# Mask and row maximum of the masked scores in one VectorE instruction per head

## The chip, the cores and the metric

One NeuronCore of a Trainium2 chip runs the whole program in one launch. The metric is the time of one execution on the device in microseconds (us), given as the median of several runs. Five engines work side by side, each through its own queue in order, and meet through semaphores: TensorE (PE in the profile; its weight loads are PEld), VectorE (DVE), ScalarE (ACT), GpSimd (POOL) and SyncE (SP), which here only starts transfers.

## The reference

The program takes x, 8 sequences of 128 rows of 256 features, through four layers. The first mixes in a small memory. The second and fourth ("one" and "three" in the kernel) are cross-attention to a context of 128 rows, with 16 heads of 64 features, each followed by a feed-forward part. The third has causal self-attention ("self", 16 heads of 16), cross-attention without a mask ("cross", 16 heads of 8) and a feed-forward part with two experts ("mlp"). What matters here is the softmax of the masked layers:

```python
sim = jnp.einsum('bhid,bhjd->bhij', q, k)
neg_inf = jnp.finfo(sim.dtype).min
sim = jnp.where(media_mask[:, None, None, :], sim, neg_inf)
attn = jax.nn.softmax(sim, axis=-1)
out = jnp.einsum('bhij,bhjd->bhid', attn, v)
...
mask = jnp.tril(jnp.ones((q.shape[-2], k.shape[-2]), dtype=bool))
scores = jnp.where(mask, scores, jnp.finfo(jnp.float32).min)
p = jax.nn.softmax(scores.astype(jnp.float32), axis=-1).astype(q.dtype)
```

## The kernel before, in words

The 8 sequences move through the layers staggered, three at a time. Each piece of work is a step, such as `soft.one:03` (softmax of unit 3, sequence 0, block "one"), and a table of words, `ORDER`, written out by hand, gives the order of all steps. Every engine walks the same table and issues its own part of each step, so each engine's queue has a fixed order and waits at its head until its semaphores allow it to go on. The digits behind a slash in the table name the PSUM bank (one of 8, each 128 x 512 fp32) into which a step's matmuls write. A bank has two semaphores, `psum_full` and `psum_emptied`; the matmuls of the next step that uses the bank wait for the second.

Scores are made in units of four heads: one bank holds 128 rows by 4 x 128 columns. For a unit of a masked block (`MASKED_BLOCKS`: "self", "one", "three"), four engines act in turn:

- TensorE fills the bank (L752 for "one" and "three", L759 for "self").
- VectorE adds the mask in one 128 x 512 instruction and writes the sum to `probs` in SBUF, one of four buffers (L1176). That empties the bank. A second instruction, which waits for the first, takes the negated maximum of each head's 128 columns (L1179) and raises `minus_max_ready`.
- ScalarE waits for that and runs four exponentials of 128 x 128 in place, each with its row sum (L1014). In the trace such an exponential is an ACTIVATE and an ACTIVATION_READ_ACCUMULATOR.
- For "one" and "three", VectorE inverts the sums (L1188) and GpSimd scales the unit (L681); then TensorE transposes it (L783).

The core of the VectorE part:

```python
scores.empty(nc.vector.tensor_tensor(unit[:], scores.bank(key)[:].rearrange("p (g n) -> p g n", g=GROUP),
                                     mask.unsqueeze(1).to_broadcast([P, GROUP, P]), ALU.add), key)
scores.wait_emptied(dve, key)
nc.vector.tensor_reduce(minus_max[:, b, h:h + g], unit[:], AX.X, ALU.max, negate=True).then_inc(s_max, 1)
```

There are 96 masked units (384 heads): 4 units for each of 8 sequences in each of 3 blocks. The blocks "cross" and "fuse" have no mask; their maximum is taken straight from the bank (L1181) and their exponentials read the bank (L1023).

Other VectorE work between the units, which the prediction speaks of: the normalised rows of a layer (L1111, L1113), the sum of the rotary embedding (L1250), products on a bank of 128 columns (L1228), the gated feed-forward products of the experts (L1314, and L1317 on partitions 64 to 127 alone), and copies of banks (L498).

Of the kernel before, what the change touches and what calls it, by code (L numbers as in the profile page):

```python
# [9 lines left out]
ALU = mybir.AluOpType  # L10
ACT = mybir.ActivationFunctionType
# [37 lines left out]

PAIRED = ("one", "self", "cross", "three")  # L50
CHUNKS = {"one": 4, "self": 2, "cross": 1, "three": 4}
WIDE = ("one", "three")
MASKED_BLOCKS = ("self", "one", "three")

# [192 lines left out]
def build(nc, a, out):  # L247
    STEPS = steps()
    with ExitStack() as ctx:
# [116 lines left out]


        names = ("fuse",) + PAIRED
        unit_no, turn_no, block_no, inv_no, shared_no, norm_no, xn_no, roped_no, gu_no, masked_no = {}, {}, {}, {}, {}, {}, {}, {}, {}, {}
        def units_at_once(block):  # L370

            return UNITS if block in ("self", "cross") else 2
# [1 line left out]
        for kind, block, q, i in STEPS:  # L374
            banks = BANKS[kind, block, q, i]
            if kind == "scores":
                if block == "fuse":
                    scores.plan(banks[0], (block, q, 0))
                else:
                    n = units_at_once(block)  # L380
                    for e in range(n):
                        scores.plan(banks[e], (block, q, n * i + e))
            elif kind == "soft":
                unit_no[block, q, i] = len(unit_no)
                if block in MASKED_BLOCKS:
                    masked_no[block, q, i] = len(masked_no)
                if (block, q) not in block_no:
                    block_no[block, q] = (len(names) * slot(block, q) + names.index(block))
            elif kind == "turn":
                turn_no[block, q, i] = len(turn_no)  # L390
                attended.plan(banks[0], ("turn", block, q, i))
            elif kind == "values":
                attended.plan(banks[0], ("values", block, q, i))
            elif kind == "inv":
                inv_no[block, q, i] = len(inv_no)
                if block in WIDE:
                    shared_no[block, q, i] = len(shared_no)
            elif kind == "xn":
                if block != "fuse":
                    xn_no[block, q] = len(xn_no)  # L400
            elif kind in ("rows", "gather"):
                pass
            else:
                products.plan(banks[0], (kind, block, q, i))
                if (kind, i) == ("qkv", 0):
                    roped_no[q] = len(roped_no)
                if kind == "gu":
                    gu_no[q, i] = len(gu_no)
            if (kind, block) in STATISTICS:
                norm_no[STATISTICS[kind, block], q] = len(norm_no)  # L410
# [573 lines left out]
        def _(act):  # L984
# [11 lines left out]
            for kind, block, q, i in STEPS:  # L996
                s = slot(block, q)
                if kind == "mem":

                    key = (kind, block, q, 0)  # L1000
                    products.wait_full(act, key)
                    bank = products.bank(key)
                    nc.scalar.activation(memT[s], bank[:, 0:D].rearrange("p (c n) -> p c n", c=DC), ACT.Copy, scale=D ** -0.5)
                    products.empty(nc.scalar.activation(mem[s], bank[:, D:2 * D], ACT.Copy), key)

                elif kind == "soft":
                    key = (block, q, i)
                    n = unit_no[key]
                    act.wait_ge(s_max, n + 1)
                    if block in MASKED_BLOCKS:  # L1010

                        b, h, unit = block_no[block, q], GROUP * i, probs[n % RING]
                        for j in range(GROUP):
                            last = nc.scalar.activation(unit[:, j, :], unit[:, j, :], ACT.Exp, bias=minus_max[:, b, h + j:h + j + 1],  # L1014
                                                        accum_out=total[:, b, h + j:h + j + 1])
                        last.then_inc(s_masked, 1)
                        continue
                    before = turn_before(key)
                    if before is not None:
                        attended.wait_full(act, before)  # L1020
                    b, h = block_no[block, q], GROUP * i
                    for j in range(1 if block == "fuse" else GROUP):
                        last = nc.scalar.activation(probs[n % RING][:, j, :], scores.bank(key)[:, j * P:(j + 1) * P], ACT.Exp,  # L1023
                                                    bias=minus_max[:, b, h + j:h + j + 1], accum_out=total[:, b, h + j:h + j + 1])
                    scores.empty(last, key)

                elif kind == "mcT":
                    key = (kind, block, q, 0)
                    products.wait_full(act, key)
                    products.empty(nc.scalar.activation(contextT[s], products.bank(key)[:, 0:D].rearrange("p (c n) -> p c n", c=DC),  # L1030
                                                        ACT.Copy), key)

                elif kind == "gate":

                    key = (kind, block, q, 0)
                    products.wait_full(act, key)
                    products.empty(nc.scalar.activation(gate_tanh[s], products.bank(key)[:, 0:D], ACT.Tanh, scale=0.5), key)
                    if ("gate", block, q, i) == first["gate", None]:
                        act.wait_ge(s_gates, 16)
                        nc.scalar.activation(tanh_gates[:], gates[:], ACT.Tanh).then_inc(s_tanh_gates, 1)  # L1040

                elif COPIED_BY.get((kind, block, q, i)) == "s":
                    copy_out(act, kind, block, q, i)

                elif kind == "ff1":
                    key = (kind, block, q, i)
                    products.wait_full(act, key)
                    products.empty(nc.scalar.activation(hidden[s][:, 4 * i:4 * i + 4, :], products.bank(key)[:].rearrange("p (c n) -> p c n", c=4),
                                                        ACT.Gelu), key)

                elif kind == "gu":
                    key = (kind, block, q, i)
                    products.wait_full(act, key)
                    n = min(2, FFULL - 2 * i) * P
                    ins = nc.scalar.activation(bin_hidden[s][:, 2 * i * P:2 * i * P + n], products.bank(key)[:, 0:n], ACT.Silu)
                    if i == 2:

                        ins = nc.scalar.activation(bin_hidden[s][64:P, FFULL * P:], products.bank(key)[0:64, P:2 * P], ACT.Silu)
                    ins.then_inc(s_silu, 1)
                    if i == 2 and q + 2 < len(BINS):  # L1060

                        e = slice(EXPERT[q + 2], EXPERT[q + 2] + 1) if q + 2 in EXPERT else None
                        if e is None:
                            act.wait_ge(s_place, 2)
                            e = bass.ds(act.value_load(which[0:1, q + 2:q + 3], min_val=0, max_val=1), 1)
                        act.dma_start(expert_gu[q % 2][:].rearrange("p c n -> p (c n)"),
                                      a["expert_gu"][e].rearrange("o p n -> (o p) n")).then_inc(s_expert_gu[q % 2], 16)

        @block_.vector
        def _(dve):  # L1070
# [44 lines left out]
            for kind, block, q, i in STEPS:  # L1115
# [49 lines left out]
                elif kind == "soft":  # L1165
# [4 lines left out]
                    if block in MASKED_BLOCKS:  # L1170
                        before = turn_before(key)
                        if before is not None:
                            attended.wait_full(dve, before)
                        unit = probs[unit_no[key] % RING]
                        mask = causal[:] if block == "self" else keep[:, q * P:(q + 1) * P]
                        scores.empty(nc.vector.tensor_tensor(unit[:], scores.bank(key)[:].rearrange("p (g n) -> p g n", g=GROUP),  # L1176
                                                             mask.unsqueeze(1).to_broadcast([P, GROUP, P]), ALU.add), key)
                        scores.wait_emptied(dve, key)
                        nc.vector.tensor_reduce(minus_max[:, b, h:h + g], unit[:], AX.X, ALU.max, negate=True).then_inc(s_max, 1)  # L1179
                        continue  # L1180
                    nc.vector.tensor_reduce(minus_max[:, b, h:h + g], scores.bank(key)[:, 0:g * P].rearrange("p (h k) -> p h k", h=g),  # L1181
                                            AX.X, ALU.max, negate=True).then_inc(s_max, 1)
# [213 lines left out]
```

## Time and profile before

| | |
|---|---|
| median of 3 runs | 659.57 us (659.01 to 659.85) |
| profiled execution: its time / its span | 659.39 us / 657.6 us |
| TensorE busy | 644.4 us (98%) |
| VectorE busy | 418.8 us (64%) |
| ScalarE busy | 429.0 us (65%) |
| GpSimd busy | 125.4 us (19%) |
| granted TensorE clock | 1.000 throughout |

The span runs from the first to the last instruction; the profiled execution's own time is 1.8 us longer. The chain of waits is the work that ended last, followed back from the last instruction: at each step to what released it, or to the instruction ahead of it on the same engine.

### The profile page before, as it was taken

The page shows a single profiled execution, that of the slowest core. Times are in us where ns is not written, and L with a number is a line of the kernel's source. Part 1 is how long each engine was busy: PE and PEld are TensorE (multiplying, and loading weights), DVE is VectorE, ACT ScalarE, POOL GpSimd, SP SyncE. Part 2 cuts the span into 40 slices and gives each one's busy share as a digit, 9 for nine tenths or more (in the row PEclk, how much of TensorE's full clock was granted, in tenths as well). Part 3 has the DMA queues.
Part 4 walks back from the last instruction along what each step waited for, and adds up shares of the span by engine and source line. Part 5 has one row for each costly group of instructions (what it writes and reads, how often), then busy time and mean ns, then how long its engine had stood idle before and what let it go on. Part 6 is the DMA issues. An engine that isn't in the chain of part 4 may idle for free.

```text
span 657.6 us, 14252 instructions
## 1 busy us (share of the span) xinstructions
PE 644.4 (98%) x5292; PEld 548.7 (83%) x5292; DVE 418.8 (64%) x1035; ACT 429.0 (65%) x1469; POOL 125.4 (19%) x168
## 2 busy tenths in 40 slices
PE   7899999999999999999999999999999999999998
PEld 5788968677889778678989789789998998989897
DVE  1786488888775577887763578657654364635630
ACT  4477747797673878788684377657865563774941
POOL 3132300001330300001330000124213031222410
DMA  8970000000000000002623643530322000000000
GB/s 287 411 285 2 1 0 2 16 26 25 11 1 1 2 1 17 9 17 57 238 72 117 238 153 119 206 121 23 132 89 73 1 25 25 2 16 18 1 1 25
DMA packets 16197, 47.18 MB, mean 72 GB/s; under 512 B 2049, under 2 KB 11265, under 8 KB 13569
## 3 DMA queue, kind: packets, MB, share of 16 engines
q1 hardware_dynamic: 13056, 31.75, 13.5%
q10 hardware_dynamic: 2304, 12.42, 5.2%
q0 software_dynamic: 768, 2.10, 1.0%
q8 instruction: 44, 0.72, 0.5%
q14 instruction: 25, 0.20, 0.1%
HBM read 41.54 MB, written 4.72 MB: 70 GB/s over the span
## 4 chain that ended last, share of the span: by engine, by line
PE 79%; ACT 11%; DVE 6%; DMA 2%; SPq 1%; issue 1%; POOL 1%; DVEq 0%; ACTq 0%
PE psum L948 17%; PE psum L885 15%; ACT probs L1014 7%; PE psum L959 7%; PE psum L783 6%; PE psum L898 6%; PE psum L968 4%; PE psum L752 4%; PE psum L806 3%; PE psum L863 3%; PE psum L860 3%; PE psum L873 2%; PE psum L814 2%; PE psum L850 2%; DMA vals<-in_causal_rope 2%; PE psum L759 1%
## 5 line engine op out<-in xcount | busy, mean ns | idle before, releaser
L1014 ACT ACTIVATE probs<-probs,minus_max 128x128 f32<-128x128 f32 x384 | 148.8, 392 | 32.8 <-DVE minus_max L1179 32.7
L674 POOL TENSOR_TENSOR rstd<-var_eps,minus_half 128x1 f32<-128x1 f32 x66 | 37.6, 570 | 348.5 <-DVE var_eps L1093 348.5
L681 POOL TENSOR_TENSOR probs<-probs,inv_total 128x512 f32<-128x512 f32 x64 | 66.1, 1041 | 109.0 <-DVE inv_total L1188 108.9
L783 PE MATMUL psum<-table,probs 128*128 128x128 f32 x520 | 72.5, 274 | 1.0 <-ACT probs L1014 0.7
L1014 ACT ACTIVATION_READ_ACCUMULATOR probs<-probs,minus_max 128x1 f32 x384 | 73.0, 190 | 0.0
L783 PEld LDWEIGHTS psum<-table,probs 128*128 128x128 f32 x520 | 59.5, 141 | 12.7 <-issue 10.3
L1179 DVE TENSOR_REDUCE minus_max<-probs 128x4 f32<-128x512 f32 x96 | 65.9, 686 | 3.3
L493 ACT ACTIVATE probsT<-psum 128x512 f32<-128x512 f32 (+1 forms) x95 | 52.3, 588 | 21.3 <-PE psum L783 19.9
L885 PEld LDWEIGHTS psum<-xnT,w_q 128*128 128x128 f32 x512 | 59.6, 192 | 3.0 <-issue 2.4
L885 PE MATMUL psum<-xnT,w_q 128*128 128x128 f32 x512 | 61.3, 275 | 0.1
L885 PE MATMUL psum<-xnT,w_ff 128*128 128x128 f32 x512 | 60.8, 276 | 0.0
L885 PEld LDWEIGHTS psum<-xnT,w_ff 128*128 128x128 f32 x512 | 59.0, 192 | 1.8 <-issue 1.4
L948 PE MATMUL psum<-w_o,queries 128*128 128x256 f32 x256 | 58.0, 379 | 0.2 <-ACT queries L493 0.2
L948 PE MATMUL psum<-w_ff,keys 128*128 128x256 f32 x256 | 57.7, 380 | 0.0
L1023 ACT ACTIVATE probs<-psum,minus_max 128x128 f32<-128x128 f32 x136 | 48.1, 393 | 11.3 <-DVE minus_max L1181 11.2
L948 PEld LDWEIGHTS psum<-w_ff,keys 128*128 128x128 f32 x256 | 48.0, 190 | 7.8 <-issue 1.6
L948 PEld LDWEIGHTS psum<-w_o,queries 128*128 128x128 f32 x256 | 47.8, 190 | 7.7 <-issue 1.8
L959 PE MATMUL psum<-bin_xnT,expert_gu 128*128 128x128 f32 x440 | 53.3, 275 | 0.0
L959 PEld LDWEIGHTS psum<-bin_xnT,expert_gu 128*128 128x128 f32 x440 | 51.3, 192 | 1.0 <-issue 0.9
L1176 DVE TENSOR_TENSOR probs<-psum,keep 128x512 f32<-128x512 f32 x64 | 43.6, 681 | 13.4 <-PE psum L752 11.4
L493 ACT ACTIVATE queries<-psum 128x512 f32<-128x512 f32 (+2 forms) x57 | 29.7, 530 | 31.9 <-PE psum L885 15.4
L1289 DVE SCALAR_TENSOR_TENSOR x<-psum,tanh_gates,x 128x256 f32<-128x256 f32 x32 | 15.3, 479 | 53.0 <-PE psum L948 53.0
(182 smaller groups left out, 1128.0 us busy)
## 6 DMA issues: line engine op xcount, KB each, us to landing
expert_gu<-in_expert_gu ACTq DMA_DIRECT2D x8, 1408.0 KB, 6.1
expert_down<-in_expert_down SPq DMA_DIRECT2D x10, 768.0 KB, 4.2
expert_gu<-in_expert_gu SPq DMA_DIRECT2D x2, 1408.0 KB, 16.1
w_ff<-in_one SPq DMA_DIRECT2D x2, 1024.0 KB, 14.8
w_ff<-in_three SPq DMA_DIRECT2D x2, 1024.0 KB, 6.0
bin_x<-rows_in SPq DMA_DIRECT2D x10, 128.0 KB, 2.3
rows_out<-bin_x SPq DMA_DIRECT2D x10, 128.0 KB, 1.7
w_kv<-in_one_kv SPq DMA_DIRECT2D x1, 1024.0 KB, 7.8
```

Source lines behind the costliest of these rows:

```text
L493: return nc.scalar.activation(out, in_, ACT.Copy, scale=scale)
L674: nc.gpsimd.tensor_tensor(rstd[:, n:n + 1], var_eps[:, n:n + 1], minus_half[:], ALU.pow).then_inc(s_rstd, 1)
L681: nc.gpsimd.tensor_tensor(unit[:], unit[:], inv_total[:, b, h:h + GROUP].unsqueeze(2).to_broadcast([P, GROUP, P]), ALU.mult).then_inc(s_sh ...
L783: last = nc.tensor.transpose(attended.bank(key)[:, j * P:(j + 1) * P], probs[b][:, j, :], ident[:])
L885: last = mm(bank[:, j * P:(j + 1) * P], w[name][:, c, t * P:(t + 1) * P], xnT[s][:, c, 0, :], start=(c == 0), stop=(c == DC - 1))
L898: last = mm(bank[:, 0:n], xnT[s][:, c, v, :], w[name][:, c, c0:c0 + n], start=(k == 0), stop=(k == 3))
L948: last = mm(bank[:, 0:width], lhs[t], weight[:, t, :], start=(t == 0), stop=(t == n - 1))
L959: last = mm(bank[:, j * P:(j + 1) * P], expert_gu[q % 2][:, c, t * P:(t + 1) * P], bin_xnT[s][:, c, :], start=(c == 0), stop=(c == DC - 1))
L1014: last = nc.scalar.activation(unit[:, j, :], unit[:, j, :], ACT.Exp, bias=minus_max[:, b, h + j:h + j + 1], accum_out=total[:, b, h + j:h ...
L1023: last = nc.scalar.activation(probs[n % RING][:, j, :], scores.bank(key)[:, j * P:(j + 1) * P], ACT.Exp, bias=minus_max[:, b, h + j:h + j ...
L1176: scores.empty(nc.vector.tensor_tensor(unit[:], scores.bank(key)[:].rearrange("p (g n) -> p g n", g=GROUP), mask.unsqueeze(1).to_broadcast ...
L1179: nc.vector.tensor_reduce(minus_max[:, b, h:h + g], unit[:], AX.X, ALU.max, negate=True).then_inc(s_max, 1)
```

## The change

For each head of a masked unit, one instruction (`tensor_tensor_reduce`) adds the mask to 128 columns of the bank, multiplies the sum by -1, writes it to `probs`, and keeps the minimum of what it wrote; a start value of 3.0e38 stands for "nothing yet". The minimum of the negated scores is the negated maximum, so `minus_max` holds what it held. The exponential takes the scale -1 to undo the sign. The wait between the two old instructions is gone. The bank is released, and ScalarE let go, by one semaphore step behind the unit's last instruction; `minus_max_ready` stays for the unmasked blocks alone, with its own count.

```diff
@@ PAIRED
+LARGEST = 3.0e38
@@ ScalarE, step "soft"
-                    act.wait_ge(s_max, n + 1)
                     if block in MASKED_BLOCKS:
+                        scores.wait_emptied(act, key)
                         b, h, unit = block_no[block, q], GROUP * i, probs[n % RING]
                         for j in range(GROUP):
-                            last = nc.scalar.activation(unit[:, j, :], unit[:, j, :], ACT.Exp, bias=minus_max[:, b, h + j:h + j + 1],
+                            last = nc.scalar.activation(unit[:, j, :], unit[:, j, :], ACT.Exp, scale=-1.0, bias=minus_max[:, b, h + j:h + j + 1],
                                                         accum_out=total[:, b, h + j:h + j + 1])
                         last.then_inc(s_masked, 1)
                         continue
+                    act.wait_ge(s_max, max_no[key] + 1)
@@ VectorE, step "soft"
-                        scores.empty(nc.vector.tensor_tensor(unit[:], scores.bank(key)[:].rearrange("p (g n) -> p g n", g=GROUP),
-                                                             mask.unsqueeze(1).to_broadcast([P, GROUP, P]), ALU.add), key)
-                        scores.wait_emptied(dve, key)
-                        nc.vector.tensor_reduce(minus_max[:, b, h:h + g], unit[:], AX.X, ALU.max, negate=True).then_inc(s_max, 1)
+                        for j in range(GROUP):
+                            ins = nc.vector.tensor_tensor_reduce(
+                                out=unit[:, j, :], in0=scores.bank(key)[:, j * P:(j + 1) * P], in1=mask, scale=-1.0, scalar=LARGEST,
+                                op0=ALU.add, op1=ALU.min, accum_out=minus_max[:, b, h + j:h + j + 1])
+                        scores.empty(ins, key)
                         continue
```

On VectorE the first masked unit of the program (block "one", bank 3, buffer `probs3`), with the row ahead of it and the next unit, stands before as

```order
61 L1157 CAST which<-which_f 128x10 [waits vector_done]
62 L1176 TENSOR_TENSOR probs3<-psum3,keep 128x512 [waits psum_full3]
63 L1179 TENSOR_REDUCE minus_max<-probs3 128x4 [waits psum_emptied3]
64 L1176 TENSOR_TENSOR probs0<-psum0,keep 128x512 [waits psum_full0]
65 L1179 TENSOR_REDUCE minus_max<-probs0 128x4 [waits psum_emptied0]
```

and with the change as

```order
61 L1161 CAST which<-which_f 128x10 [waits vector_done]
62 L1181 ISA probs3,minus_max<-psum3,keep 128x128 [waits psum_full3]
63 L1181 ISA minus_max 128x1
64 L1181 ISA probs3,minus_max<-psum3,keep 128x128
65 L1181 ISA minus_max 128x1
66 L1181 ISA probs3,minus_max<-psum3,keep 128x128
67 L1181 ISA minus_max 128x1
68 L1181 ISA probs3,minus_max<-psum3,keep 128x128
69 L1181 ISA minus_max 128x1
70 L1181 ISA probs0,minus_max<-psum0,keep 128x128 [waits psum_full0]
```

So the one instruction per head in the source is two on the engine: the streaming one, and one that reads the accumulator out into `minus_max`. A unit is eight instructions in place of two, with a wait at the first alone. All of them cover the same 128 partitions.

On ScalarE the first unit's exponentials stand before as

```order
46 L1014 ACTIVATE probs3,total<-probs3,minus_max 128x128 [waits minus_max_ready]
47 L1014 ACTIVATE probs3,total<-probs3,minus_max 128x128 x3
48 L1014 ACTIVATE probs0,total<-probs0,minus_max 128x128 [waits minus_max_ready]
```

and with the change as

```order
46 L1017 ACTIVATE probs3,total<-probs3,minus_max 128x128 [waits psum_emptied3]
47 L1017 ACTIVATE probs3,total<-probs3,minus_max 128x128 x3
48 L1017 ACTIVATE probs0,total<-probs0,minus_max 128x128 [waits psum_emptied0]
```

Number and place are the same; what is waited for is the release of the bank. TensorE, GpSimd and SyncE issue the same instructions in the same order.

## Rows read from the trace of the kernel before

**Rows 1.** The page's first part: busy us (share of the span) and instructions.

```profile
PE 644.4 (98%) x5292; PEld 548.7 (83%) x5292; DVE 418.8 (64%) x1035; ACT 429.0 (65%) x1469; POOL 125.4 (19%) x168
```

**Rows 2.** The waits, all engines: who waited for whom: us, times, longest.

```profile
ACT probs L1014 <- DVE minus_max L1179: 32.7, 30, 3.3
```

**Rows 3.** The waits of PE alone, same columns.

```profile
PE psum L873 <- DVE heads L1111: 1.8, 3, 0.7
...
PE psum L783 <- ACT probs L1014: 0.7, 2, 0.4
...
PE psum L907 <- DVE heads L1250: 0.5, 1, 0.5
...
PE psum L873 <- DVE heads L1113: 0.3, 1, 0.3
```

**Rows 4.** The chain of waits: start us, us, what; its VectorE pieces on masked units.

```profile
36.96 0.70 DVE probs L1176
...
37.69 0.70 DVE minus_max L1179
...
45.49 0.69 DVE probs L1176
...
104.33 0.70 DVE probs L1176
...
130.98 0.61 DVE probs L1176
...
273.02 0.64 DVE probs L1176
...
327.94 0.70 DVE probs L1176
...
459.52 0.61 DVE probs L1176
```

**Rows 5.** Timeline around the first masked unit: start us, us, engine line op.

```profile
36.96 0.69 DVE L1176 TENSOR_TENSOR probs<-psum,keep 128x512 f32<-128x512 f32 x1 [0.26 <-PE psum L752]
...
37.69 0.69 DVE L1179 TENSOR_REDUCE minus_max<-probs 128x4 f32<-128x512 f32 x1
...
38.29 0.68 DVE L1176 TENSOR_TENSOR probs<-psum,keep 128x512 f32<-128x512 f32 x1
38.41 0.40 ACT L1014 ACTIVATE probs<-probs,minus_max 128x128 f32<-128x128 f32 x1 [1.70 <-DVE minus_max L1179]
38.72 0.19 ACT L1014 ACTIVATION_READ_ACCUMULATOR probs<-probs,minus_max 128x1 f32 x1
38.81 0.39 ACT L1014 ACTIVATE probs<-probs,minus_max 128x128 f32<-128x128 f32 x1
```

**Rows 6.** Timeline of VectorE at 318 us: a 64-partition instruction, then 128 columns.

```profile
318.24 0.29 DVE L1317 TENSOR_TENSOR bin_hidden<-psum,bin_hidden 64x128 f32<-64x128 f32 x1
318.56 0.29 DVE L1228 TENSOR_TENSOR queries<-psum,heads 128x128 f32<-128x128 f32 x1
318.77 0.17 DVE L1188 RECIPROCAL inv_total<-total 128x4 f32<-128x4 f32 x1
318.85 0.66 DVE L1176 TENSOR_TENSOR probs<-psum,keep 128x512 f32<-128x512 f32 x1
```

**Rows 7.** Groups by line and shape, VectorE: busy us, mean ns.

```profile
L1093 DVE TENSOR_SCALAR var_eps<-square 128x1 f32<-128x1 f32 x34 | 5.2, 154 | 1.2
```

**Rows 8.** The line L1176: who waited for it (none is named).

```profile
who waited for it (us, times):
busy tenths in 40 slices 0021011010011021100110011001200010101200
```

**Rows 9.** Timeline around 135 us, VectorE's last unit of four, then PEld.

```profile
135.05 0.68 DVE L1176 TENSOR_TENSOR probs<-psum,causal 128x512 f32<-128x512 f32 x1
...
135.88 0.63 PEld L725 LDWEIGHTS psum<-ctxT_rest,w_mem 128*128 128x128 f32 x4
```

**Rows 10.** Busy time by stretch (PE, PEld, DVE, ACT, POOL): VectorE's fullest.

```profile
104.00:140.00 36.00, 34.48 (x298) 25.44 (x293) 31.28 (x72) 29.38 (x120) 2.83 (x4) 1.00 0.06 16
```

More of the change, by code:

```diff
@@ L368, in build @@
         names = ("fuse",) + PAIRED
-        unit_no, turn_no, block_no, inv_no, shared_no, norm_no, xn_no, roped_no, gu_no, masked_no = {}, {}, {}, {}, {}, {}, {}, {}, {}, {}
+        unit_no, turn_no, block_no, inv_no, shared_no, norm_no, xn_no, roped_no, gu_no, masked_no, max_no = {}, {}, {}, {}, {}, {}, {}, {}, {}, {}, {}
         def units_at_once(block):
@@ L386, in build @@
                     masked_no[block, q, i] = len(masked_no)
+                else:
+                    max_no[block, q, i] = len(max_no)
                 if (block, q) not in block_no:
```

## The prediction

> **What bounds the kernel now.** I read the page's first part, then the waits, the chain of waits, and the timeline at the masked units. TensorE is busy for 644.4 of 657.6 us [rows 1]: what the other engines save is worth something only where TensorE stands still, and 13.2 us of that is all there is, the first loads included. VectorE, the engine that the change touches, is busy for 64%, so its time as such is not what ends the program. What counts is lateness. ScalarE waits 30 times, 32.7 us in all, for the row maximum of a masked unit [rows 2], the largest wait that the change can reach. Little of it arrives at TensorE: of its own waits, two are put down to the masked exponentials (0.7 us), and five to VectorE instructions that stand in its queue among the masked units (three for L1111, one each for L1113 and L1250, 2.6 us together) [rows 3]. The chain of waits runs through the mask addition of seven of the 96 masked units, at 37.0, 45.5, 104.3, 131.0, 273.0, 327.9 and 459.5 us [rows 4]. At these seven a shorter unit can shorten the program.
>
> **What a unit costs now.** At the first, the mask addition starts at 36.96 us and the maximum at 37.69, 0.73 later, since it waits for the first to end; the next unit starts at 38.29, 0.60 behind that [rows 5]. So a unit takes 1.33 us of VectorE's queue. ScalarE starts at 38.41, 1.45 us after the unit began, 0.03 after the maximum ended.
>
> **What it costs with the change.** Eight instructions without a wait between them. The trace has no such pair, so I build it from the nearest rows.
> - The streaming part: 128 columns from a bank, with a second operand from SBUF. L1228 is that, less the minimum: it is 0.29 us long, and the next instruction starts 0.21 us after it started, before it has ended [rows 6]. I take 0.21.
> - The read of the accumulator writes one column. VectorE's single-column instructions are 0.154 us long [rows 7], and the instruction behind such a small one (L1188) starts 0.08 after it [rows 6]. ScalarE has the same kind of pair: its accumulator read starts 0.31 after an exponential of 0.40 us, so before that has ended, and the next exponential 0.09 behind the read [rows 5]. I take 0.08; the two engines agree.
> - A head is then 0.29 us, a unit 4 x 0.29 = 1.16, which is 0.17 less than 1.33. The last read ends 3 x 0.29 + 0.21 + 0.16 = 1.24 after the unit's start, and ScalarE starts 0.03 later, at 1.27 in place of 1.45: 0.18 sooner.
>
> The ends of this price: with 0.20 for the streaming part and 0.07 for the read, both the least that overlapping rows leave room for, a head is 0.27 and ScalarE starts about 0.25 sooner. The other end is a pair whose parts don't overlap; that is the rival below, since it turns the sign.
>
> **The sum.** Seven units on the chain times 0.18 us is 1.3 us. To this come the five waits of TensorE for a VectorE instruction in the queue: each gains 0.17 per masked unit that stands ahead of it without a pause. I count one unit for three of the five, 0.5 us. Together 1.8 us. The profiled execution took 659.39 us, so 657.6; the median of the runs stands 0.18 us above that execution, so the forecast for the median is 659.57 - 1.8 = **657.8 us**. VectorE as a whole loses about 96 x 0.17 = 16 us of busy time, nearly all of it off the path.
>
> **What I cost at nothing.** The bank is released 1.24 us after a unit's start in place of 0.69 (the end of the mask addition), 0.55 later. No engine is named as waiting for L1176 [rows 8], so today the release is covered. The narrowest place that I found is at 135 us, where four units of "self" follow each other: the last releases its bank at 135.05 + 0.68 = 135.73, and TensorE starts to load for that bank's next step (L725) at 135.88, 0.15 later [rows 9]. There the three units ahead bring the fourth forward by 3 x 0.17 = 0.5 us, which cancels the later release; without that cover the place would cost 0.55 - 0.15 = 0.4 us, once. The exponential's scale of -1 is a constant in an instruction that is issued anyway. ScalarE's new wait takes the place of the old one at the same spot in its queue, and nothing is queued behind it that was not before. GpSimd's and SyncE's queues are not passed by anything; GpSimd gets its units at most earlier.
>
> **Rivals.**
>
> *Hidden behind the next longest path (same).* Seven links become 0.18 shorter, but beside each runs another path that may be almost as long: ScalarE's own queue of exponentials, or TensorE's work of other sequences. Just behind the unit at 131.0 us ScalarE is 29.4 us busy in a stretch of 36 [rows 10]. For this speaks that TensorE's waits are so short: 0.7 us over two places [rows 3] leaves 0.35 for each, hardly twice the saving. Against it, that the chain does pass through these units. If half of the gain is lost: -0.9 us, 658.7.
>
> *The accumulator read is held (slower).* One mechanism: the read, or the instruction behind it, starts only when the one ahead has ended. The place is between the two instructions of each head. The trace shows the price of a hold once: L1228 starts 0.32 us after L1317, which is 0.29 long and works on 64 partitions only [rows 6]. With a hold behind the streaming part alone a head is 0.32 + 0.08 = 0.40, a unit 1.60, and ScalarE starts 3 x 0.40 + 0.32 + 0.16 + 0.03 = 1.71 after the unit's start, 0.26 later than today. The break-even is a head of 0.33 for the queue and 0.35 for ScalarE's start. On the seven chain units that is +1.8 us; if all 30 waits of ScalarE pass it on, +7.8; the middle of these is about +4.8, 664.4 us. With holds on both sides a head comes to some 0.50, ScalarE starts 0.6 later, and the 30 waits give +18, 677 us. The queue would not be full even then in its fullest stretch at the smaller price (31.3 of 36 us, and 8 units at 0.27 more make 33.5 [rows 10]), so it is lateness that would cost, not VectorE's capacity. Against it: all eight instructions cover the same 128 partitions, and ScalarE's pair overlaps [rows 5]. For it: an accumulator has to be complete before it can be read, and no row shows VectorE do that.
>
> The Trainium skill has a rule that speaks against the change: "VectorE: DVE Perf Modes", section "The DRAIN you can't avoid", says that after every VectorE instruction the pipeline must empty before the next one starts, and the page's rules for authors conclude that one should keep the number of instructions low. By that rule each instruction costs its whole length: as an estimate from this case's lengths, a unit would be 4 x (0.29 + 0.154) = 1.78 us against 2 x 0.69 = 1.38 now, and with 30 waits of 0.4 us the time some 12 us longer, about 671. This trace doesn't agree for instructions without a wait between them: 0.21 from start to start behind 0.29 of length [rows 6]. The same page, in its section on two Vector instructions with no wait between them, lists an accumulator read as an instruction of its own that is held only where the starting quadrant of an operand changes, which is not so here; no row of this case shows it.
>
> *It doesn't do what it says.* "One instruction per head" is two on the engine, and the sum counts both. That the sums and signs are as described can be read from the code, so I give this no chance of its own.
>
> **How the numbers follow.** The forecast, a head near 0.29 with most of the chain's gain arriving: 0.62. The gain half hidden, or a head of 0.31 to 0.34 that gives it back: 0.20. A held pair: 0.18. A measurement of this kernel can tell about 0.2%, 1.3 us, from no change, so faster means below 658.25 and slower above 660.9. The forecast's own range is 656.6 (0.25 sooner on seven places and three in the queue, 2.5 us, and 0.4 for the spread of the runs) to 658.3. The range for 8 in 10 takes in the hidden case and its spread and the break-even, up to 660.6, and leaves the held pair out.
>
> **What would show it.** In the profile after: L1181 as two groups of 384 each, near 0.29 and 0.16 us, with starts about 0.29 apart from head to head (0.40 or more would be the hold); VectorE busy near 403 us; ScalarE's wait for the maximum down from 32.7 us to about 27 (30 x 0.18 less); an exponential 1.27 us behind its unit's start in place of 1.45; still no engine that waits long for a bank that L1181 releases. TensorE's busy share up a little. I am wrong in the mechanism if the starts are 0.29 apart and the time has not fallen, and in the price if they are 0.33 or more apart.

## The result, and the profile after

The changed kernel takes **656.19 us** (median of 9 runs, 655.99 to 658.53) against 659.57 us before (9 runs): a ratio of 0.995, 95% interval 0.9936 to 0.9963. That is 3.4 us faster, by more than the 0.2% that a measurement of this kernel can tell. A second series on another occasion gave 656.31 against 659.55, ratio 0.9949 (0.9933 to 0.9964). The forecast was 657.8 us with a range from 656.6: the direction was right, the gain nearly twice as large as forecast, and the measured time lies 0.4 us below the range.

The profiled execution took 655.99 us, its span is 654.2 us. The first part of its page (busy us, share of the span, instructions), and the chain of waits by engine:

```profile
PE 642.9 (98%) x5292; PEld 549.1 (84%) x5292; DVE 380.0 (58%) x1611; ACT 429.4 (66%) x1469; POOL 125.5 (19%) x168
...
PE 86%; ACT 7%; DVE 4%; DMA 2%; SPq 1%; issue 1%; POOL 0%; DVEq 0%
```

VectorE lost 38.8 us of busy time [rows 1], TensorE did the same 5,292 matmuls, and the span became 3.4 us shorter. So nine tenths of what VectorE saved was worth nothing to the program, as was to be expected of an engine off the path. The chain now runs through TensorE for 86% of the span, where it was 79%.

The groups of the new line, by shape (columns: busy us, mean ns of one | idle before):

```profile
L1181 DVE CUSTOM_DVE_ANT_0 probs<-psum,keep 128x128 f32<-128x128 f32 x256 | 57.5, 286 | 14.9 <-PE psum L755 11.6
```

With the 128 on the causal mask these are 384 instructions of 0.286 us. Behind each stands a read of the accumulator, 384 of 0.083 us. What matters is not their length but when the next begins. The timeline at the first masked unit, VectorE and ScalarE:

```profile
36.72 0.29 DVE L1181 CUSTOM_DVE_ANT_0 probs<-psum,keep 128x128 f32<-128x128 f32 x1 [0.26 <-PE psum L755]
36.94 0.08 DVE L1181 DVE_READ_ACCUMULATOR2_ANT minus_max<- 128x1 f32 x1
36.94 0.29 DVE L1181 CUSTOM_DVE_ANT_0 probs<-psum,keep 128x128 f32<-128x128 f32 x1
...
37.15 0.29 DVE L1181 CUSTOM_DVE_ANT_0 probs<-psum,keep 128x128 f32<-128x128 f32 x1
...
37.57 0.08 DVE L1181 DVE_READ_ACCUMULATOR2_ANT minus_max<- 128x1 f32 x1
37.66 0.29 DVE L1181 CUSTOM_DVE_ANT_0 probs<-psum,keep 128x128 f32<-128x128 f32 x1
37.69 0.40 ACT L1017 ACTIVATE probs<-probs,minus_max 128x128 f32<-128x128 f32 x1 [1.21 <-DVE minus_max L1181]
```

The reader is to see that the read of the first head and the second head's instruction have the same start, 36.94. **The read takes no time of the queue.** Head follows head every 0.21 us, the streaming time alone. ScalarE starts 37.69 - 36.72 = 0.97 us after the unit's start, where it was 1.45 [rows 5]: 0.48 us sooner, and not 0.18 as forecast. The next unit starts 0.94 us after the first, 0.85 where nothing comes between, in place of 1.33.

The waits that answer to [rows 2] and [rows 3] (us in total, times, longest):

```profile
ACT probs L1017 <- DVE minus_max L1181: 22.7, 22, 2.8
```

and on TensorE's side:

```profile
PE psum L876 <- DVE heads L1115: 1.3, 2, 0.7
...
PE psum L786 <- ACT probs L1017: 0.5, 2, 0.3
PE psum L910 <- DVE heads L1255: 0.5, 1, 0.5
```

ScalarE waits 10 us less, 22 times in place of 30. TensorE's named waits hardly changed: one of the three for the line that is now L1115 is gone. TensorE's standstill by the page, span less busy time, fell by 1.9 us only, from 13.2 to 11.3; the other 1.5 us went out of its busy time (644.4 to 642.9), although the matmuls are the same. So short pauses lie inside what the page counts as busy, and the view of waits doesn't name them. One of them stands at 70 us in the table below: in the kernel before, TensorE's L783 starts at 70.14, some 0.14 us behind the end of GpSimd's product (L681), but the timeline has TensorE busy with L873 up to 70.13.

**Where the 3.4 us arise.** TensorE works in the same order in both kernels, so the nth weight load of one trace is the nth of the other. I took the difference of their start times all along. It is constant except at some dozen places, and these are where time was won. Of the 3.40 us, 0.24 come before the first masked unit (it starts at 36.72 in place of 36.96), in the first loads, and have nothing to do with the change; this start differs from 36.47 to 37.48 us between the profiled executions below. So in what follows I take the span less the start of the first masked unit: 657.6 - 36.96 = 620.64 before, 654.2 - 36.72 = 617.48 after, a gain of **3.16 us**. (Spans are printed to 0.1 us, so such gains are good to some 0.1 us.) It arises so (us in the time of the kernel before; the other columns belong to experiments below):

| place | after | seven only | other 89 | pad of 396 | pad of 590 |
|---|---|---|---|---|---|
| 49 to 55 | -0.35 | -0.36 | 0 | -0.35 | -0.15 |
| 70 | -0.20 | 0 | -0.20 | -0.20 | 0 |
| 101 to 117 | -0.19 | -0.14 | -0.06 | -0.19 | +0.60 |
| 129 to 150 | -0.58 | -0.48 | +0.06 | -0.58 | +0.01 |
| 259 to 292 | -0.15 | +0.08 | 0 | -0.27 | +0.16 |
| 319 | -0.24 | 0 | -0.23 | -0.16 | -0.14 |
| 338 to 342 | -0.48 | -0.47 | 0 | -0.48 | -0.64 |
| 390 to 433 | -0.27 | 0 | -0.27 | -0.34 | -0.08 |
| 462 | -0.44 | -0.40 | -0.06 | 0 | +0.19 |
| 567 | 0 | 0 | 0 | 0 | +0.81 |
| 584 to 623 | -0.25 | 0 | -0.19 | -0.21 | +0.03 |

(Steps under 0.06 us are left out, so the columns add up to within 0.1 us of the spans.) The seven units of [rows 4] stand ahead of the places at 55, 117, 138, 277, 342 and 462. Together these gave some 2.1 us in the changed kernel, of which the two at 342 and 462, and the one at 138, gave the whole of their 0.44 to 0.48 us. The others gave less, because another path was right behind. The chain of waits shows that at the first stretch; before, it runs over ScalarE's exponentials (start us, us, what):

```profile
38.41 3.19 ACT probs L1014 x16
43.09 1.54 ACT probs L1014 x8
46.93 1.65 ACT probs L1014 x8
```

After, the same stretch of the chain is TensorE's alone, so a still earlier start of ScalarE wins nothing there:

```profile
37.59 1.98 PE psum L888 x16
40.43 1.78 PE psum L888 x16
42.21 1.99 PE psum L755 x32
45.48 2.02 PE psum L888 x16
```

### The profile page after: what moved, and what is told of

It is laid out like the page before. It is cut to its first block, busy times and chain, and to the rows that moved or that the text cites. A ratio compares the mean times of both kernels' runs of the same rounds, so it can differ in the third digit from the quotient of the medians.

```text
span 654.2 us, 14828 instructions
## 1 busy us (share of the span) xinstructions
PE 642.9 (98%) x5292; PEld 549.1 (84%) x5292; DVE 380.0 (58%) x1611; ACT 429.4 (66%) x1469; POOL 125.5 (19%) x168
## 4 chain that ended last, share of the span: by engine, by line
PE 86%; ACT 7%; DVE 4%; DMA 2%; SPq 1%; issue 1%; POOL 0%; DVEq 0%
PE psum L951 18%; PE psum L888 17%; PE psum L962 8%; PE psum L786 7%; PE psum L901 6%; PE psum L755 5%; PE psum L809 4%; ACT probs L1017 4%; PE psum L971 4%; PE psum L866 3%; PE psum L863 3%; PE psum L876 2%; PE psum L817 2%; PE psum L853 2%; DMA vals<-in_causal_rope 2%; ACT probs L1027 1%
## 5 line engine op out<-in xcount | busy, mean ns | idle before, releaser
L1017 ACT ACTIVATE probs<-probs,minus_max 128x128 f32<-128x128 f32 x384 | 148.6, 393 | 23.2 <-DVE minus_max L1181 22.7
L1181 DVE CUSTOM_DVE_ANT_0 probs<-psum,keep 128x128 f32<-128x128 f32 x256 | 57.5, 286 | 14.9 <-PE psum L755 11.6
L888 PEld LDWEIGHTS psum<-xnT,w_q 128*128 128x128 f32 x512 | 59.6, 192 | 3.0 <-issue 2.4
L888 PE MATMUL psum<-xnT,w_q 128*128 128x128 f32 x512 | 61.3, 275 | 0.1
L888 PE MATMUL psum<-xnT,w_ff 128*128 128x128 f32 x512 | 60.8, 276 | 0.0
L888 PEld LDWEIGHTS psum<-xnT,w_ff 128*128 128x128 f32 x512 | 59.1, 192 | 1.6 <-issue 1.2
L1052 ACT ACTIVATE keys<-psum 128x512 f32<-128x512 f32 x32 | 18.9, 597 | 24.7 <-PE psum L888 24.4
```

What stands on the lines that cost most here:

```text
L888: last = mm(bank[:, j * P:(j + 1) * P], w[name][:, c, t * P:(t + 1) * P], xnT[s][:, c, 0, :], start=(c == 0), stop=(c == DC - 1))
L1181: ins = nc.vector.tensor_tensor_reduce(out=unit[:, j, :], in0=scores.bank(key)[:, j * P:(j + 1) * P], in1=mask, scale=-1.0, scalar=LARGEST ...
```

## The experiments

Three theories stood at the start. **A**: the gain is ScalarE's earlier start, at the seven units of the chain alone (7 x 0.48 = 3.4). **B**: it is VectorE's shorter queue, 0.48 us at each of the 96 units, wherever somebody waits for that queue. **C**: the table above read as it stands, 2.0 us at the seven and 1.1 us elsewhere, mostly by ScalarE's start. Every kernel was measured against the kernel before on the same chip, which took 659.26 to 659.55 us there. All but the last column of this table are medians; the last is the gain from the start of the first masked unit to the end of the span, which a single trace gives without the first loads:

| kernel | us | ratio to before (95%) | after the first unit's start |
|---|---|---|---|
| changed, again | 656.31 | 0.9949 (0.9933 to 0.9964) | -3.23 |
| seven units only | 657.77 | 0.9977 (0.9962 to 0.9992) | -1.84 |
| the other 89 | 658.55 | 0.9986 (0.9973 to 0.9998) | -1.04 |
| pad of 396 on VectorE | 656.92 | 0.9969 (0.9957 to 0.998) | -2.82 |
| ScalarE late at the seven | 657.30 | 0.9972 (0.996 to 0.9984) | -2.02 |
| wait between heads | 658.88 | 0.9991 (0.9981 to 1.0) | -0.54 |
| start by head | 655.57 | 0.9937 (0.9922 to 0.9953) | -3.73 |
| two passes by head | 659.85 | 0.9995 (0.9984 to 1.0006) | +0.42 |
| pad of 590 on VectorE | 660.01 | 1.001 (0.9998 to 1.0021) | +0.76 |

### One part alone: seven units, and the other 89

```diff
+CHAIN = {("one", 0, 0), ("one", 1, 2), ("self", 1, 2), ("self", 2, 2), ("self", 5, 2), ("one", 7, 0), ("three", 1, 2)}
...
+                        if not fused(*key):
+                            scores.empty(nc.vector.tensor_tensor(...), key)
+                            scores.wait_emptied(dve, key)
+                            nc.vector.tensor_reduce(minus_max[:, b, h:h + g], unit[:], AX.X, ALU.max, negate=True).then_inc(s_max, 1)
+                            continue
```

Here `fused` asks whether the unit is in CHAIN, or, in the second kernel, whether it is not.

> The fused instructions at only seven of the 96 masked units, those that the chain of the kernel before ran through; the other 89 keep the two passes. Theory A (all of the gain is ScalarE's earlier start at these seven, 7 x 0.48 = 3.4 us): about 656.2 us. Rival B (the gain is VectorE's shorter queue, 96 x 0.48 = 46 us of its time, wherever it is waited for): 7/96 of 3.4, so about 659.3. Theory C (as the starts of the same weight loads in the two traces read: 2.0 us arise at the seven, 1.1 us at other places, the rest before the first masked unit): about 657.5.

> The converse: the seven units of the chain keep the two passes, the other 89 have the fused instructions. Theory A: about 659.6 us, as before. Rival B: about 656.4. Theory C: 1.1 to 1.4 us faster than before, about 658.3.

Measured: 657.77 and 658.55 us, 1.84 and 1.04 us gained behind the first unit's start. This is theory C's split (657.5 and 658.3). Seven units of 96 carry some six tenths of the gain, far more than B's 7%, and A is wrong as well, since the other 89 are worth a microsecond by themselves. The two parts make 2.88 us, against 3.16 to 3.23 for both, so some 0.3 us depends on doing both, most of it at 259 to 292 us. The table by place shows the two columns falling apart neatly: the seven have 55, 117, 138, 342 and 462, the others 70, 319, 390 to 433, and 584 to 623.

### VectorE's queue given back, ScalarE left early

```diff
                         scores.empty(ins, key)
+                        m = masked_no[key]
+                        nc.vector.tensor_reduce(pad_out[:, m:m + 1], keep[:, 0:396], AX.X, ALU.max)
```

> The changed kernel, with a reduction of 396 columns on VectorE behind the fourth head of each masked unit, whose result nobody reads: VectorE's queue is given back some 0.5 us a unit (a reduction of 512 columns lasts 0.686 us), ScalarE's start and the bank's release stay as early as in the changed kernel. Theory A: no loss, 656.2 us. Rival B: all of the gain is lost, about 659.5. Theory C: only what was won at waits for VectorE's queue is lost, 0.5 to 1.1 us: 656.7 to 657.3.

In its trace the pad holds the queue for 0.48 us: it starts at 37.63 and the next unit at 38.11, while ScalarE starts 0.97 us after its unit's start as before.

```profile
36.78 0.29 DVE L1182 CUSTOM_DVE_ANT_0 probs<-psum,keep 128x128 f32<-128x128 f32 x1 [0.26 <-PE psum L756]
...
37.63 0.56 DVE L1187 TENSOR_REDUCE pad_out<-keep 128x1 f32<-128x396 bf16 x1
37.75 0.40 ACT L1018 ACTIVATE probs<-probs,minus_max 128x128 f32<-128x128 f32 x1 [1.22 <-DVE minus_max L1182]
...
38.11 0.28 DVE L1182 CUSTOM_DVE_ANT_0 probs<-psum,keep 128x128 f32<-128x128 f32 x1
```

With VectorE's queue per unit back at 1.33 us, 2.82 of the 3.16 us stay, and the median is 656.92. That is theory C's range, and B's 659.5 is out. By the table nearly all of the loss is at one place, 462 us. The chain there tells why. In the kernel before, ScalarE does not stand in it at all behind the seventh unit:

```profile
459.52 0.61 DVE probs L1176
...
460.15 0.69 DVE minus_max L1179
460.84 0.61 DVE probsT L498
461.45 0.14 issue
461.58 1.53 PE psum L968 x6
```

What TensorE waits for is the copy L498, which stands behind the unit in VectorE's queue. In the changed kernel this stretch of the chain is TensorE's (L971 starts at 458.65); with the pad VectorE is back in it, the pad included:

```profile
457.40 0.20 DVE probs L1182
...
457.62 0.48 DVE pad_out L1187
458.09 0.61 DVE probsT L502
...
458.84 2.83 PE psum L972 x12
```

So six of the seven units were worth ScalarE's start, and the seventh was worth VectorE's queue.

### ScalarE late at the seven, VectorE's queue left short

```diff
+                        if key in CHAIN:
+                            pad_no[key] = len(pad_no)
+                            for r in range(3):
+                                nc.scalar.activation(pad_out[:, pad_no[key], r, :], keep[:, 0:8], ACT.Exp, scale=0.0)
```

> The changed kernel, with three activations of 8 columns on ScalarE ahead of the first exponential of the seven units of the chain, results unread (an activation of one column lasts 0.2 us, so the exponentials start some 0.4 to 0.6 us later there); VectorE's queue is that of the changed kernel. Theory A: the gain is gone, about 659.5 us. Rival B: 656.2, as after. Theory C: some 2.0 us are lost, about 658.2.

The three small activations begin when the first exponential did, and it begins 0.31 us later, less than I had estimated:

```profile
37.48 0.29 DVE L1188 CUSTOM_DVE_ANT_0 probs<-psum,keep 128x128 f32<-128x128 f32 x1 [0.26 <-PE psum L758]
...
38.45 0.41 ACT L1022 ACTIVATE pad_out<-keep 128x8 bf16<-128x8 bf16 x3 [1.22 <-DVE minus_max L1188]
...
38.76 0.39 ACT L1024 ACTIVATE probs<-probs,minus_max 128x128 f32<-128x128 f32 x1
```

It loses 1.14 us (2.02 gained in place of 3.16), and 1.2 in the medians against the kernel before (2.08 gained in place of 3.24). By A 7 x 0.31 = 2.2 would go, by B nothing. The 658.2 us of theory C were meant for the whole 0.48 us; in proportion to 0.31, its 2.0 us become 1.3, which is near. At 462 us it loses nothing: its step there is -0.41, as in the changed kernel, which agrees with the pad on VectorE.

### A wait between the heads

```diff
                                 op0=ALU.add, op1=ALU.min, accum_out=minus_max[:, b, h + j:h + j + 1])
+                            if j < GROUP - 1:
+                                m = masked_no[key]
+                                ins.then_inc(s_head[m % RING], 1)
+                                dve.wait_ge(s_head[m % RING], (m // RING) * (GROUP - 1) + j + 1)
                         scores.empty(ins, key)
+                        scores.wait_emptied(dve, key)
```

> The changed kernel with a semaphore wait behind each of the first three heads of a masked unit, so that each of its instructions ends before the next begins (0.286 us each and some 0.05 between): a unit of about 1.35 us again, ScalarE's start about as late as before. Theory C (the gain is ScalarE's earlier start, where it is waited for): nearly all of the gain is gone, 658.8 to 659.5 us. A theory by which the fusion itself is worth something apart from these two times (fewer bytes read from SBUF, less VectorE work) expects 657 or less.

```profile
36.70 0.29 DVE L1182 CUSTOM_DVE_ANT_0 probs<-psum,keep 128x128 f32<-128x128 f32 x1 [0.26 <-PE psum L756]
36.92 0.08 DVE L1182 DVE_READ_ACCUMULATOR2_ANT minus_max<- 128x1 f32 x1
37.04 0.29 DVE L1182 CUSTOM_DVE_ANT_0 probs<-psum,keep 128x128 f32<-128x128 f32 x1
```

A head now takes 0.34 us and ScalarE starts at 38.04, 1.34 us after the unit's start. 0.54 us of gain is left, and the median, 658.88 us, can't be told from no change. This is the break-even of the prediction (a head of 0.33 for the queue, 0.35 for ScalarE's start), reached on purpose: the fused instructions do the same work as in the changed kernel, with fewer passes over SBUF than before, and it is worth next to nothing once they don't overlap.

### Two passes, but a start by head

This takes the kernel before and fuses nothing; the maximum is taken head by head, so that ScalarE can start early.

```diff
-                        nc.vector.tensor_reduce(minus_max[:, b, h:h + g], unit[:], AX.X, ALU.max, negate=True).then_inc(s_max, 1)
+                        for j in range(GROUP):
+                            nc.vector.tensor_reduce(minus_max[:, b, h + j:h + j + 1], unit[:, j, :], AX.X, ALU.max, negate=True).then_inc(s_max, 1)
```

> The kernel before, with nothing fused: the mask is added over four heads at once as before, then four reductions of 128 columns in place of one of 512, and ScalarE begins each head's exponential when its maximum is there. ScalarE's start comes about 1.05 us after the unit's start (before 1.45, after 0.97), VectorE's queue is some 0.2 us longer a unit than before. Theory C: most of the gain without the fusion, less what the longer queue costs (0.48 us a unit cost some 0.4 in all): 656.6 to 657.6. Rival B: slower than before, by 0.2/0.48 of 3.4, about 660.8.

```profile
36.84 0.69 DVE L1178 TENSOR_TENSOR probs<-psum,keep 128x512 f32<-128x512 f32 x1 [0.26 <-PE psum L753]
37.57 0.86 DVE L1182 TENSOR_REDUCE minus_max<-probs 128x1 f32<-128x128 f32 x4
...
37.89 0.40 ACT L1015 ACTIVATE probs<-probs,minus_max 128x128 f32<-128x128 f32 x1 [1.29 <-DVE minus_max L1182]
38.35 0.68 DVE L1178 TENSOR_TENSOR probs<-psum,keep 128x512 f32<-128x512 f32 x1
```

ScalarE started 1.05 us after the unit's start, as meant, and VectorE's queue took 1.51 us a unit in place of 1.33. **Theory C failed here**: it expected 656.6 to 657.6, and the kernel takes 659.85, no gain at all. Nor was it B's 660.8. An earlier start of ScalarE is not enough. TensorE waits longer for the product that GpSimd makes (0.4 us, before 0.2) and for VectorE's copy `probsT` (0.4, before 0.2), and newly for VectorE's `vals`:

```profile
PE psum L784 <- POOL probs L682: 0.4, 1, 0.4
PE psum L969 <- DVE probsT L499: 0.4, 1, 0.4
...
PE psum L784 <- DVE vals L1279: 0.3, 1, 0.3
```

That suggested a theory **D**: VectorE's queue has some room, which the kernel before used up, and past that every further tenth costs.

### The pad on VectorE, longer

This is the pad of 396 columns with `keep[:, 0:590]` in place of `keep[:, 0:396]`, so that the queue alone is as long as in the two passes by head.

> The changed kernel with an unread reduction behind each masked unit as in the run with 396 columns, now of 590, some 0.68 us: VectorE's queue is that of the two passes split by head (about 1.5 us a unit), ScalarE's start and the bank's release stay as early as in the changed kernel. Theory D (a queue longer than the 1.33 us of the kernel before costs at new places, where reciprocals and copies then come late, and this is what took the gain from the two passes by head): 658 to 659.5 us. Theory C as it stood (some 0.4 us for 0.48 of queue, in proportion): 656.8 to 657.1.

660.01 us, +0.76 behind the first unit's start: 0.2 us more of queue a unit than with the short pad costs 3.6 us, where the first 0.48 cost 0.3. (By the medians against the kernel before, 3.2 and 0.8.) The direction is D's, and more than it expected (658 to 659.5). Most of it arises at 101, 135, 462 and 567 us, where the two passes by head lose as well. At the last of these, three units stand together in VectorE's queue, and behind them the row statistics and the reciprocals that GpSimd needs (kernel with the pad of 590):

```profile
564.72 0.17 DVE L1196 RECIPROCAL inv_total<-total 128x4 f32<-128x4 f32 x1
...
565.06 0.18 DVE L1196 RECIPROCAL inv_total<-total 128x4 f32<-128x4 f32 x1 [0.17 <-ACT probs L1018]
```

and the same place in the kernel before:

```profile
563.75 0.17 DVE L1188 RECIPROCAL inv_total<-total 128x4 f32<-128x4 f32 x1
...
564.42 3.04 POOL L681 TENSOR_TENSOR probs<-probs,inv_total 128x512 f32<-128x512 f32 x3
565.16 0.18 DVE L1188 RECIPROCAL inv_total<-total 128x4 f32<-128x4 f32 x1 [1.25 <-ACT probs L1014]
```

Before, VectorE stood idle 1.25 us there, waiting for ScalarE; with the pad of 396 it is 0.78, with the pad of 590 0.17. The chain of waits tells what this did. With the pad of 590 it runs through VectorE's queue to TensorE, at 101 us by way of the copies and at 567 us by way of GpSimd's product:

```profile
99.30 0.68 DVE pad_out L1187
...
104.28 0.61 DVE probsT L502
...
105.02 1.08 PE psum L818 x32
...
562.82 0.68 DVE pad_out L1187
...
565.43 2.02 POOL probs L685 x2
...
567.59 0.63 PE psum L787 x4
```

The chain of the two passes by head takes the same way at both places (`probsT` L499 at 103.72, GpSimd's L682 at 564.80), and at 138 us both chains reach TensorE from VectorE's `vals`. In the kernel before, and with the pad of 396, the chain at 101 and at 567 us is TensorE's alone. So theory D is shown at these places: the two kernels whose queue is longer than 1.33 us lose there because VectorE's later work comes late, although ScalarE starts early.

### A start by head in the changed kernel

```diff
+                            if j < GROUP - 1:
+                                act.wait_ge(s_head[m % RING], (m // RING) * (GROUP - 1) + j + 1)
+                            else:
+                                scores.wait_emptied(act, key)
                             last = nc.scalar.activation(unit[:, j, :], unit[:, j, :], ACT.Exp, scale=-1.0, ...
...
+                            if j < GROUP - 1:
+                                ins.then_inc(s_head[masked_no[key] % RING], 1)
```

> The changed kernel with a semaphore for each head: ScalarE begins a head's exponential when that head is written, some 0.3 us after the unit's start in place of 0.97, and the heads follow each other on VectorE every 0.21 us while an exponential takes 0.385, so ScalarE waits for the first alone. VectorE's queue is unchanged. Theory C: 0.31 us of lateness at the seven cost some 1.2 us, so 0.63 us less of it gives up to 2.4 more, less what the next path keeps: 654.6 to 655.7. Rival B (VectorE's queue): 656.2, as after.

> The kernel with a semaphore for each head once more: 655.5 us, 0.5 to 0.8 below the changed kernel.

> The changed kernel once more, beside the other three on the same chip: 656.2 us, and 656.9 at most.

```profile
37.09 0.29 DVE L1186 CUSTOM_DVE_ANT_0 probs<-psum,keep 128x128 f32<-128x128 f32 x1 [0.26 <-PE psum L756]
...
37.42 0.40 ACT L1022 ACTIVATE probs<-probs,minus_max 128x128 f32<-128x128 f32 x1 [0.58 <-DVE minus_max L1186]
```

ScalarE starts 0.33 us after the unit's start. 655.57 us (5 runs, 655.47 to 656.03) stand against 656.31 (5 runs, 656.18 to 656.60) for the changed kernel on the same chip; no run of the one lies within the runs of the other. A second series gave 655.69 (655.29 to 655.82). So this kernel **beats both**, by 0.6 to 0.7 us. This is less than the 0.2% named above; that it is real rests on the runs side by side and on the aligned traces, where it is won at two places, some 0.3 us each, at 138 and 342 us (0.1 and 0.3 in the second series). It is at the small end of the gain that C expected, and 0.64 us of earlier start wins no more than this. In the chain of the changed kernel TensorE's own work is the longest path at 55 and 462 us already; at 110 to 116 us and at 272 to 281 us it is still ScalarE's exponentials, but their start is set by TensorE's matmuls (L888 up to 108.23, L876 up to 272.01) and not by a maximum. The same for the units without a mask, whose exponentials read the bank itself, wasn't tried: VectorE and ScalarE would then read one bank at the same time.

## Why the prediction was right, and where it was wrong

- **What bounds the kernel: right in the main.** Only TensorE's pauses could be won; 38.8 us less of VectorE gave 3.2. The 13.2 us were not quite all there is, since 1.5 us of the gain went out of TensorE's busy time as the page counts it. The seven units of the chain were the main place: alone they gave 1.84 us.
- **The streaming part of a head: right.** 0.21 us from start to start, taken from [rows 6], and 0.286 us of length against 0.29.
- **The read of the accumulator: wrong, and this is the step that failed.** The prediction put it at 0.08 us of the queue behind each head, with 0.07 as the least "that overlapping rows leave room for". It takes 0: the read and the next head's instruction start together. Its length is 0.083 us, not 0.154, so the row of a single-column instruction [rows 7] was no measure for it either. A unit takes 0.85 us in place of 1.16, and ScalarE starts 0.97 us after the unit's start in place of 1.27. The bound on the side of the gain was drawn from two other instructions, although nothing in the trace excluded 0; with 0 the range would have reached below 656.2.
- **The sum over the seven: too large a count, on too small a price.** With the true 0.48 us the same sum would have given 3.4 us at the seven alone. They gave 1.84 when they alone were changed (some 2.1 by place in the changed kernel), whole at three places, a part at the others, because another path stood right behind. The rival "hidden behind the next longest path" was right for half of the places. With 0.48 us for both prices, at seven links and three units of queue, the prediction's sum would have been 4.8 us, and the time 654.8: the price too small and the count too large partly cancelled, and that the forecast came as near as 1.6 us is in part luck.
- **The five waits in VectorE's queue: wrong places.** 0.5 us were expected there. One of the three for L1111 is gone, but it is the one at 341.68 us behind the sixth unit of the chain, so it was counted twice; L1250's, at 128 us, is still 0.5. In its place about 1.0 us came at 70, 319, 390 to 433 and 584 to 623 us, where the view of waits names nobody. The timeline of the kernel before does: there TensorE starts some 0.14 us behind an end in another queue, GpSimd's product at 70.00 us, VectorE's L1317 at 318.53 and L1250 at 390.18, ScalarE's L494 at 585.68, the same 0.14 us that stands ahead of L968 at 461.58. That these gains come from the 89 other units is shown. Since they nearly all stay with VectorE's queue given back, ScalarE's earlier start, passed on through these queues, is the likely cause; that was not tested by itself.
- **ScalarE's start as the one cause: nearly.** At the seventh unit (459.52) it was the copy behind the unit in VectorE's queue, as the chain of the kernel before shows. The prediction took one price for all seven and did not look at what followed the maximum in the chain.
- **The hold: didn't occur.** Starts are 0.21 us apart under instructions 0.286 us long, and the read starts (36.94) before the instruction whose accumulator it reads has ended (37.01). A break-even at a head of 0.33 to 0.35 us was right: 0.34 left 0.54 us. The Trainium skill's rule in "VectorE: DVE Perf Modes", section "The DRAIN you can't avoid", would have made a unit longer than before, some 671 us by the prediction's estimate; the 0.21 us contradict it for these instructions, and the section itself adds that an instruction that is not held starts earlier. The section of the same page of the Trainium skill on two Vector instructions with no wait between them, by which an accumulator read is an instruction of its own that is held only where the starting quadrant changes, agrees with this trace.
- **The bank's later release, costed at nothing: right.** Only ScalarE is named as waiting for L1181. The cover was real: with the pad of 590 columns TensorE does wait 0.23 us for L1182 at the place that the prediction named (its L729, at 137.40 us).
- **The signs to look for**: VectorE busy 380.0 us (403 forecast), ScalarE's wait 22.7 us (27), both beyond the forecast, in the direction of a read that costs nothing.

## What to carry to other kernels

An operation that no row shows has a least price of nothing until a row excludes it; what costs is the distance from start to start, not the length of a row. Before a saving is multiplied by the links of a chain, read in the chain what each link waits for next (another engine, or the same queue), and how far behind the next path is: here three places of six gave the full saving. An engine with a third of its time free can still have a queue at its limit: padding it behind the work in question, in two sizes, shows the room it has, and here the first 0.48 us a unit cost 0.3 us in all and the next 0.2 us cost 3.6 (0.8 and 3.2 by the medians).

## What the runs showed of the hardware that I had not expected

- VectorE's read of an accumulator starts together with the instruction behind it (36.94 and 36.94 us) and delays it by nothing: heads follow each other every 0.21 us, as the instruction without a read in [rows 6]. On ScalarE the next exponential starts 0.09 us behind the start of the read [rows 5]; what the read costs there no run shows.
- A semaphore between such instructions costs 0.12 to 0.13 us a head (0.34 in place of 0.21), more than half as much again as the streaming itself.
- Three activations of 8 columns on ScalarE take 0.31 us of its queue, about 0.10 each.
